# Three words for four in the candidate sums of a two-layer recurrence: a shorter scan and one matmul more per step

## The chip, the cores and the metric

The kernel runs on one core of one Trainium2 chip. The metric is the device time of one execution in microseconds; the median of the runs counts. A profiled execution gives the trace, and its own time is named beside its span. The engines are TensorE (PE; its weight loads are PEld), VectorE (DVE), ScalarE (ACT), GpSimd (POOL) and SyncE (SP).

## What is computed

Two recurrent layers of width 256 run over 512 steps for a batch of 8, each added to its input. The first is an LSTM, the second a gated unit; the change lies in the second, in `memory_state`:

```
# layer 0, per step
a = x_t @ Wx + b + h @ Wh
i, f, o = sigmoid(a[0:256]), sigmoid(a[256:512]), sigmoid(a[512:768]);  g = tanh(a[768:1024])
c = f * c + i * g;   h = o * tanh(c);   x1_t = x_t + h
# layer 1, per step
hidden, output = split(sigmoid(concat([x1_t, h]) @ w_W + w_b))
memory_state = x1_t @ wx_W + wx_b + hidden * (h @ wh_W + wh_b)
h = output * h + (1 - output) * tanh(memory_state);   out_t = x1_t + h
```

## The kernel before

Channels lie on the 128 partitions, in two halves (`K = 2`), so one step of one quantity is 16 values per partition: 2 halves of 8 batch rows. Every operand of a matmul is split into two fp16 parts, a high one and the low rest (`PART = 2`), both for the weights (`..._parts`, index `q` in `tile`) and for the moving values. A recurrent product thus has, for each half of the outputs, two weight parts by two input halves: eight matmuls in all per gate, each with a weight load of its own.

The work runs in slots, one per step t. The second layer runs twelve steps behind the first (`LAG`), as u = t - 12. Eight steps make a chunk (`CH`), and each quantity has a PSUM bank per chunk, two by turns: `b_i_hid`, `b_g_out`, `b_f_o`, `b_mem`. One bias matmul opens a bank; then the input products of a whole chunk are added in matmuls of 64 or 128 columns (`first_inputs`, `second_inputs`), and in each step the recurrent products (`recurrent`, `recurrent_input`). The code places these input matmuls by hand, a few per slot, ahead of the second layer's recurrent products and behind them. The order on each engine is the order in the code; engines wait on semaphores.

TensorE's slot is: the first half of the i products (they wait for `h0_high`, VectorE's L418), then f (waits for `h0_ready`, L432), g, the rest of i, o (waits for `z_f`), input matmuls, then hid (waits for `h1_ready`, L377), out and the candidate's recurrent product into `b_mem`, and the rest of the slot's input matmuls. The second slot of a chunk (`tt == 1`) places the input products of `b_mem`: numbers 0 to 4 ahead of hid and 5 to 7 behind the candidate.

The high and low product columns stand apart in PSUM. For most gates VectorE adds them by a reduction over two (`add_parts`, L322: `z_f`, `z_g`, `z_o`, `z_hid`, `z_out`). For `memory_state` a scan does it, together with the product by `hidden`: for each value the bank holds four words side by side, two recurrent ones (`s_cand`, parts 0 and 1) and two input ones (`s_mem`, parts 0 and 1). With the factors 0, 1, hidden, 1 (`hid_fours`) the scan `state = factor * state + term` leaves the result in every fourth element of `mem` (L436), from which ScalarE takes the tanh (L306). The bias matmul of `b_mem` writes every second word. An input matmul of `b_mem` reads both parts of a value from `x1_parts`, where they are neighbours, and writes both into neighbouring words; POOL fills `x1_parts`.

VectorE's slot ends: `z_hid`, L418, L425, `z_out`, L432, the scan L436, L440; the next slot begins with `z_f`.

Of the kernel before, what the change touches and what calls it, by code (L numbers as in the profile page):

```python
# [5 lines left out]
def recurrent_layers(nc, x, state0, wx0, wh0, wx1, wh1, biases, out):  # L6
# [29 lines left out]
    with ctx:  # L36
        def sb(name, shape, dt=F32):
            return ctx.enter_context(nc.sbuf_tensor(name, shape, dt))
# [20 lines left out]
        chosen = sb("chosen", [P, NG * CH * S], F16)  # L59
        cond = sb("cond", [P, S])  # L60


        XRING, X1RING = 8, 4
        x_parts = sb("x_parts", [P, XRING, HC, K, PART, B], F16)
        x1_parts = sb("x1_parts", [P, X1RING, HC, K, B, PART], F16)
        h0_parts = sb("h0_parts", [P, K, PART, B], F16)
        h1_parts = sb("h1_parts", [P, K, PART, B], F16)

# [12 lines left out]
        cell = sb("cell", [P, 2 * S])  # L81
        t_cell = sb("t_cell", [P, S])

        hid_fours = sb("hid_fours", [P, 4 * S])
        mem = sb("mem", [P, 4 * S])
        keep_pairs = sb("keep_pairs", [P, 2 * S])
        mix_pairs = sb("mix_pairs", [P, 2 * S])

# [18 lines left out]
        s_hid = [t[:, SPAN:3 * SPAN].rearrange("p (q t m b) -> p t m q b", q=PART, t=CH, m=K) for t in b_ih]  # L107
        s_g, s_out = section(b_gu, 0), section(b_gu, 1)
        s_f, s_o = section(b_fo, 0), section(b_fo, 1)
        terms = [t[:, :].rearrange("p (t m b two q) -> p t m q b two", t=CH, m=K, two=2, q=PART) for t in b_mem]  # L110
        s_cand, s_mem = [t[:, :, :, :, :, 0] for t in terms], [t[:, :, :, :, :, 1] for t in terms]

        def terms_of(par, tt):
            return b_mem[par][:, 4 * S * tt:4 * S * (tt + 1)]

        dma_x0, dma_x, dma_small = sem("dma_x0"), sem("dma_x"), sem("dma_small")
        dma_w = {n: sem("dma_" + n) for n in WCOLS}
# [46 lines left out]
        def even(t):  # L164
            return t[:, :].rearrange("p (s two) -> p s two", two=2)[:, :, 0]

        def fourth(t, n):
            return t[:, :].rearrange("p (s four) -> p s four", four=4)[:, :, n]

        def halves(t):  # L170
            return t.rearrange("p (k b) -> p k b", k=K)
# [17 lines left out]
        @block.gpsimd  # L189
        def _(pool):  # L190
            pool.memset(full[:, :], VS).then_inc(full_set, 1)
            pool.wait_ge(full_set, 1)
            for at in (0, LOW):
                pool.affine_select(out=unit[at:at + LOW, :], in_=full[at:at + LOW, :], compare_op=ALU.is_equal, fill=0.0,
                                   base=0, pattern=[[-1, NB]], channel_multiplier=1).then_inc(unit_ready, 1)
            pool.wait_ge(unit_ready, 2)
            pool.memset(i_pairs[:, :], 0.0)
            pool.memset(keep_pairs[:, :], 0.0)
            for n, factor in enumerate((0.0, 1.0, 0.0, 1.0)):
                ins = pool.memset(fourth(hid_fours, n), factor)  # L200
            ins.then_inc(factors_zero, 1)

            def x_part(par, q):
                return x_parts[:, par, :, :, q].rearrange("p t k b -> p (t k) b")

            def x1_part(par, q):
                return x1_parts[:, par, :, :, :, q].rearrange("p t k b -> p (t k) b")

            def batches(c):
                return chunk(c).rearrange("p (n b) -> p n b", b=B)  # L210

            def calm(t):
                if t - LAG >= 0:
                    pool.wait_ge(z_out_ready, min(t - LAG + 1, STEPS))


            def x_scale(c):
                pool.tensor_scalar_mul(chunk(c), chunk(c), VS).then_inc(x_up, 1)  # L220

            def x_parts_of(c):
                pool.wait_ge(x_up, c + 1)
                pool.tensor_copy(x_part(c % XRING, 0), batches(c)).then_inc(x_hi, 1)
                pool.wait_ge(x_hi, c + 1)
                pool.tensor_tensor(x_part(c % XRING, 1), batches(c), x_part(c % XRING, 0), ALU.subtract).then_inc(x_split, 1)

            AHEAD, LATE = 6, LAG // HC
            pool.wait_ge(dma_x0, 16)
            for c in range(AHEAD):  # L230
                x_scale(c)
                x_parts_of(c)
            for c in range(CHUNKS + LATE):
                if (c + AHEAD) * HC == FIRST:
                    pool.wait_ge(dma_x, 16)
                t = c * HC + HC - 1
                if c < CHUNKS:
                    pool.wait_ge(h0_whole, (c + 1) * HC)
                    calm(t)
                    pool.tensor_tensor(chunk(c), h0_all[:, c % 2 * HC:c % 2 * HC + HC].rearrange("p t s -> p (t s)"),  # L240
                                       chunk(c), ALU.add).then_inc(x1_sum, 1)
                    pool.wait_ge(x1_sum, c + 1)
                    pool.tensor_copy(x1_part(c % X1RING, 0), batches(c)).then_inc(x1_hi, 1)
                    calm(t + 1)
                    pool.wait_ge(x1_hi, c + 1)
                    pool.tensor_tensor(x1_part(c % X1RING, 1), batches(c), x1_part(c % X1RING, 0), ALU.subtract).then_inc(x1_split, 1)
                if c + AHEAD < CHUNKS:
                    x_scale(c + AHEAD)
                    calm(t + 2)
                    x_parts_of(c + AHEAD)  # L250
                n = c - LATE
                if 0 <= n:
                    pool.wait_ge(h1_whole, (n + 1) * HC)
                    calm(t + 3)
                    pool.wait_ge(x1_down, n + 1)
                    first = (n * HC + LAG) % RING
                    pool.tensor_tensor(chunk(n).rearrange("p (t s) -> p t s", t=HC), h1_all[:, first:first + HC, :, 1],
                                       chunk(n).rearrange("p (t s) -> p t s", t=HC), ALU.add).then_inc(out_ready, 1)
                if 0 <= n + 1 < CHUNKS:
                    pool.wait_ge(x1_split, n + 2)  # L260
                    pool.tensor_scalar_mul(chunk(n + 1), chunk(n + 1), 1 / VS).then_inc(x1_down, 1)

        @block.scalar
        def _(act):
# [15 lines left out]
            def slot(t):  # L280
# [17 lines left out]
                    act.activation(t_cell[:, :], odd(cell), ACT.Tanh).then_inc(cell_tanh, 1)  # L298
                if 0 <= u:
                    act.wait_ge(z_hid_ready, u + 1)  # L300
                    act.activation(fourth(hid_fours, 2), z_hid[:, :], ACT.Sigmoid, scale=1 / ACC).then_inc(mem_terms, 1)  # L301

                    act.wait_ge(z_out_ready, u + 1)
                    act.activation(odd(keep_pairs), z_out[:, :], ACT.Sigmoid, scale=-1 / ACC).then_inc(keep_ready, 1)  # L304
                    act.wait_ge(mem_ready, u + 1)
                    act.activation(even(mix_pairs), fourth(mem, 3), ACT.Tanh, scale=-1 / ACC).then_inc(mix_terms, 1)  # L306

            for t in range(SLOTS):
                slot(t)
# [2 lines left out]
        def _(dve):  # L312
# [67 lines left out]
            def slot(t):  # L380
# [52 lines left out]
                                    ALU.subtract).then_inc(h0_ready, 1)  # L433
                if l1:
                    dve.wait_ge(mem_terms, 2 * u + 2)
                    V.tensor_tensor_scan(out=mem[:, :], data0=hid_fours[:, :], data1=terms_of(par1, uu),  # L436
                                         initial=0.0, op0=ALU.mult, op1=ALU.add).then_inc(mem_ready, 1)

                    dve.wait_ge(keep_ready, u + 1)
                    V.scalar_tensor_tensor(out=odd(mix_pairs), in0=odd(keep_pairs), scalar=1.0,  # L440
                                           in1=h1_all[:, (t - 1) % RING, :, 1], op0=ALU.subtract,
                                           op1=ALU.mult).then_inc(mix_terms, 1)
# [6 lines left out]
        def _(pe):  # L449
# [16 lines left out]
                bias_mm(b_fo[par][:, 0:2 * SPAN], 4, 2, True)  # L466

            def biases_mem(par):
                bias_mm(b_mem[par][:, :].rearrange("p (n q) -> p n q", q=PART)[:, :, 0], 6, 2, True)

            PER = PART * K * K
            X = 5 * PER
# [23 lines left out]
            def second_inputs(c, lo, hi):  # L496
# [1 line left out]
                    return  # L498
                par = c % 2
                at = c * CH // HC % X1RING  # L500
                inputs = x1_parts[:, at:at + CH // HC].rearrange("p c t k b q -> p (c t) k b q")
                if lo == 0:
                    if c == 0:
                        pe.wait_ge(lo_ready["wx1"], 2 * K)
                    pe.wait_ge(x1_split, (c + 1) * CH // HC)
                for n in range(lo, hi):
                    sums, tiles = ((s_mem, MEM), (s_hid, HID), (s_out, OUT))[n // PER]
                    j, q, k = n // (PART * K) % K, n // K % PART, n % K
                    o, values = sums[par][:, :, j], inputs[:, :, k]

                    if sums is s_mem:
                        o = o.rearrange("p t q b -> p t b q")
                    else:
                        values = values.rearrange("p t b q -> p t q b")
                    mm(o, tile("wx1", q, k, tiles[j]), values)


            def recurrent(sums, tt, tiles, matrix, h, twice=True):
# [29 lines left out]
            def slot(t):  # L548
# [22 lines left out]
                if c <= FULL:  # L571
# [3 lines left out]
                        biases_i_hid(other)  # L575
                        biases_mem(other)
                    if tt == 1:
                        second_inputs(c - 1, 0, 5)
                    if tt == 2:
                        biases_g_out(other)  # L580
                        second_inputs(c - 1, 8, 12)
                    if tt == 3:
                        second_inputs(c - 1, 15, 21)
                if c + 1 < FULL:
                    if tt == 4:
                        biases_f_o(other)
# [28 lines left out]

                if c <= FULL:
                    if tt == 1:
                        second_inputs(c - 1, 5, 8)
                    if tt == 2:
                        second_inputs(c - 1, 12, 15)  # L620
                    if tt == 3:
                        second_inputs(c - 1, 21, 24)
                if c + 1 < FULL:
                    if tt == 0:
                        first_inputs(c + 1, 0, 5)
# [45 lines left out]
```

## Time and profile before

| | |
|---|---|
| median of 3 runs | 1186.57 us (1186.19 to 1186.58) |
| profiled execution | 1186.96 us, its span 1185.2 us |
| granted TensorE clock, mean over the span | 0.987 |
| busy: PE, DVE, ACT, POOL | 1163.2, 1001.2, 769.5, 320.6 us |
| matmuls | 37235 |
| input matmuls of `b_mem` | 512, of 128 columns |
| scans L436 | 512, of 64 elements |

Busy time of TensorE is counted from a matmul's start to its modelled end. Matmuls overlap: a 32-column matmul has a duration of 176 ns, and eight of them can start within 0.2 us. How long TensorE is held by a group is therefore read from the starts of the group and of the next one, and a duration is used to compare two shapes or two output layouts.

### The profile page before, as it was taken

Reading aid. Unit: us, or ns where it says so; the run is one execution under the profiler, and the core shown is the slowest. Engines: PE = TensorE matmul, PEld = TensorE weight load, DVE = VectorE, ACT = ScalarE, POOL = GpSimd, SP = SyncE. Lnnn points to the kernel's source line nnn. Section 1 sums busy time; section 2 is a strip of 40 time slices with the busy share of each in tenths; the row PEclk is TensorE's granted clock in tenths of the full one; section 3 lists DMA queues with packets and bytes.
Section 4 is the critical chain, followed back from the end, with each engine's and each line's share of the span. In section 5 each row is a group of like instructions: output and inputs, shape, how many; then the busy total and the mean of one; then the engine's idle time right before and its main releaser. Section 6 shows DMA issues by size and latency. Waiting matters only on the chain.

```text
span 1185.2 us, 88163 instructions
## 1 busy us (share of the span) xinstructions
PE 1163.2 (98%) x37235; PEld 1122.2 (95%) x37235; DVE 1001.2 (84%) x7723; ACT 769.5 (65%) x4109; POOL 320.6 (27%) x1037
## 2 busy tenths in 40 slices
PE   5999999999999999999999999999999999999997
PEld 5899999999999999999999999999999999999996
DVE  7788888888888888888888888888888888888885
ACT  4566666666666666666666666666666666666662
POOL 4222222222222222222222222222222222222210
PEclk9999999999999999999999999999999999999996
DMA  6000000000000000000000000000000000000000
GB/s 268 4 10 4 10 9 9 9 9 5 9 10 9 10 9 5 9 10 9 9 10 5 10 9 10 9 9 6 9 10 9 10 9 6 9 9 9 10 9 7
DMA packets 6076, 17.72 MB, mean 15 GB/s; under 512 B 784, under 2 KB 4912, under 8 KB 5296
## 3 DMA queue, kind: packets, MB, share of 16 engines
q1 hardware_dynamic: 5472, 12.06, 2.7%
q8 instruction: 292, 4.78, 1.7%
q14 instruction: 104, 0.85, 0.2%
q10 hardware_dynamic: 208, 0.02, 0.0%
HBM read 7.89 MB, written 4.19 MB: 10 GB/s over the span
## 4 chain that ended last, share of the span: by engine, by line
PE 96%; DVE 2%; ACT 1%; DMA 0%; issue 0%; ACTq 0%; POOLq 0%; DVEq 0%
PE b_i_hid L451 32%; PE b_f_o L451 27%; PE b_g_out L451 23%; PE b_mem L451 14%; DMA bias<-biases 0%; DVE mem L436 0%; DVE h_all L367 0%; ACT mix_pairs L306 0%; DVE h_parts L377 0%; DVE h_parts L373 0%; ACT hid_fours L301 0%; DVE z_hid L322 0%; ACT o_gate L296 0%; DVE z_o L322 0%; DVE wh_parts L318 0%
## 5 line engine op out<-in xcount | busy, mean ns | idle before, releaser
L451 PE MATMUL b_i_hid<-h_parts,wh_parts 128*128 128x16 f16 (+2 forms) x12288 | 542.1, 172 | 9.9 <-DVE h_parts L377 5.2
L451 PEld LDWEIGHTS b_i_hid<-h_parts,wh_parts 128*128 128x128 f16 x12288 | 427.5, 96 | 46.0 <-DVE h_parts L377 23.0
L451 PE MATMUL b_f_o<-h_parts,wh_parts 128*128 128x32 f16 (+1 forms) x8192 | 374.2, 177 | 0.0
L451 PE MATMUL b_g_out<-h_parts,wh_parts 128*128 128x32 f16 (+1 forms) x8192 | 359.1, 175 | 0.0
L451 PEld LDWEIGHTS b_g_out<-h_parts,wh_parts 128*128 128x128 f16 x8192 | 277.5, 96 | 0.1
L451 PEld LDWEIGHTS b_f_o<-h_parts,wh_parts 128*128 128x128 f16 x8192 | 273.2, 96 | 2.2
L451 PE MATMUL b_mem<-h_parts,wh_parts 128*128 128x32 f16 (+1 forms) x4096 | 198.9, 190 | 0.0
L322 DVE TENSOR_REDUCE z_hid<-b_i_hid 128x16 f32<-128x32 f32 x512 | 98.1, 192 | 119.0 <-PE b_i_hid L451 119.0
L301 ACT ACTIVATE hid_fours<-z_hid 128x16 f32<-128x16 f32 x512 | 118.4, 231 | 117.4 <-DVE z_hid L322 117.4
L289 ACT ACTIVATE f_gate<-z_f 128x16 f32<-128x16 f32 x512 | 110.9, 217 | 119.3 <-DVE z_f L322 119.1
L296 ACT ACTIVATE o_gate<-z_o 128x16 f32<-128x16 f32 x512 | 110.4, 216 | 100.0 <-DVE z_o L322 99.7
L306 ACT ACTIVATE mix_pairs<-mem 128x16 f32<-128x16 f32 x512 | 118.5, 231 | 51.3 <-DVE mem L436 2.6
L451 PEld LDWEIGHTS b_mem<-h_parts,wh_parts 128*128 128x128 f16 x4096 | 149.3, 97 | 0.2
L436 DVE TENSOR_TENSOR_SCAN mem<-hid_fours,b_mem 128x64 f32<-128x64 f32 x512 | 146.9, 287 | 1.3
L322 DVE TENSOR_REDUCE z_f<-b_f_o 128x16 f32<-128x32 f32 x512 | 98.0, 191 | 47.4 <-PE b_f_o L451 3.0
L304 ACT ACTIVATE keep_pairs<-z_out 128x16 f32<-128x16 f32 x512 | 111.6, 218 | 18.6
L451 PE MATMUL b_i_hid<-x_parts,wx_parts 128*128 128x64 f16 (+1 forms) x1536 | 121.5, 202 | 0.0
L367 DVE TENSOR_TENSOR_SCAN h_all<-keep_pairs,mix_pairs 128x32 f32<-128x32 f32 x512 | 110.1, 215 | 2.8 <-ACT mix_pairs L306 2.8
L298 ACT ACTIVATE t_cell<-cell 128x16 f32<-128x16 f32 x512 | 110.9, 217 | 0.0
L411 DVE TENSOR_TENSOR_SCAN cell<-i_pairs,cell_terms_at 128x32 f32<-128x32 f32 x512 | 110.3, 216 | 0.0
L451 PE MATMUL b_f_o<-x_parts,wx_parts 128*128 128x128 f16 x1024 | 110.1, 220 | 0.0
L294 ACT ACTIVATE cell_terms_at<-z_g 128x16 f32<-128x16 f32 x512 | 107.0, 209 | 0.0
(61 smaller groups left out, 1866.0 us busy)
## 6 DMA issues: line engine op xcount, KB each, us to landing
out<-xs SPq DMA_DIRECT2D x32, 128.0 KB, 1.7
xs<-x SPq DMA_DIRECT2D x1, 3840.0 KB, 20.0
stage<-wx SPq DMA_DIRECT2D x1, 1024.0 KB, 5.7
stage<-wh SPq DMA_DIRECT2D x1, 1024.0 KB, 7.7
stage<-wx SPq DMA_DIRECT2D x1, 768.0 KB, 9.1
stage<-wh SPq DMA_DIRECT2D x1, 768.0 KB, 10.5
xs<-x SPq DMA_DIRECT2D x1, 256.0 KB, 2.8
bias<-biases ACTq DMA_DIRECT2D x2, 8.0 KB, 4.6
```

The costliest lines, as they stand in the source:

```text
L289: act.activation(f_gate[:, :], z_f[:, :], ACT.Sigmoid, scale=1 / ACC).then_inc(f_ready, 1)
L294: act.activation(even(cell_terms_at), z_g[:, :], ACT.Tanh, scale=1 / ACC).then_inc(cell_terms, 1)
L296: act.activation(o_gate[:, :], z_o[:, :], ACT.Sigmoid, scale=1 / ACC)
L298: act.activation(t_cell[:, :], odd(cell), ACT.Tanh).then_inc(cell_tanh, 1)
L301: act.activation(fourth(hid_fours, 2), z_hid[:, :], ACT.Sigmoid, scale=1 / ACC).then_inc(mem_terms, 1)
L304: act.activation(odd(keep_pairs), z_out[:, :], ACT.Sigmoid, scale=-1 / ACC).then_inc(keep_ready, 1)
L306: act.activation(even(mix_pairs), fourth(mem, 3), ACT.Tanh, scale=-1 / ACC).then_inc(mix_terms, 1)
L322: V.tensor_reduce(halves(z[:, :]), sums.rearrange("p m q b -> p m b q"), AX.X, ALU.add).then_inc(done, 1)
L367: V.tensor_tensor_scan(out=h1_all[:, (u + LAG) % RING].rearrange("p s two -> p (s two)"), data0=keep_pairs[:, :], data1=mix_pairs[:, :], i ...
L411: V.tensor_tensor_scan(out=cell[:, :], data0=i_pairs[:, :], data1=cell_terms_at[:, :], initial=0.0, op0=ALU.mult, op1=ALU.add).then_inc(ce ...
L436: V.tensor_tensor_scan(out=mem[:, :], data0=hid_fours[:, :], data1=terms_of(par1, uu), initial=0.0, op0=ALU.mult, op1=ALU.add).then_inc(me ...
L451: return nc.tensor.matmul(o, w, rhs, start=start, stop=True, skip_group_check=True)
```

## The change

The bank `b_mem` holds three words per value instead of four: the two recurrent parts and one word to which both parts of the input product are added. It uses 384 of the bank's 512 words. The scan runs over 48 elements with the factors 0, 1, hidden (`hid_threes`). An input matmul now reads one part at a time, so that the eight of 128 columns per chunk become sixteen of 64; each column lands three words from the one before it. The recurrent products land three words apart too, where it was four. The bias matmul still has 256 columns, into words 0 and 2 of each three. `x1_parts` is laid out by part, `[.., K, PART, B]`, so that the parts of a value are no longer neighbours. The numbers in the hand-placed order follow: 0 to 9 and 10 to 15 in the second slot of a chunk, and the rest is shifted by eight.

```diff
-        x1_parts = sb("x1_parts", [P, X1RING, HC, K, B, PART], F16)
+        x1_parts = sb("x1_parts", [P, X1RING, HC, K, PART, B], F16)
...
-        hid_fours = sb("hid_fours", [P, 4 * S])
-        mem = sb("mem", [P, 4 * S])
+        hid_threes = sb("hid_threes", [P, 3 * S])
+        mem = sb("mem", [P, 3 * S])
...
-        terms = [t[:, :].rearrange("p (t m b two q) -> p t m q b two", t=CH, m=K, two=2, q=PART) for t in b_mem]
-        s_cand, s_mem = [t[:, :, :, :, :, 0] for t in terms], [t[:, :, :, :, :, 1] for t in terms]
+        terms = [t[:, 0:3 * SPAN].rearrange("p (t m b three) -> p t m three b", t=CH, m=K, three=3) for t in b_mem]
+        s_cand, s_mem = [t[:, :, :, 0:PART] for t in terms], [t[:, :, :, PART] for t in terms]
...
-            for n, factor in enumerate((0.0, 1.0, 0.0, 1.0)):
-                ins = pool.memset(fourth(hid_fours, n), factor)
+            for n, factor in enumerate((0.0, 1.0, 0.0)):
+                ins = pool.memset(third(hid_threes, n), factor)
...
-                    V.tensor_tensor_scan(out=mem[:, :], data0=hid_fours[:, :], data1=terms_of(par1, uu),
+                    V.tensor_tensor_scan(out=mem[:, :], data0=hid_threes[:, :], data1=terms_of(par1, uu),
...
-                bias_mm(b_mem[par][:, :].rearrange("p (n q) -> p n q", q=PART)[:, :, 0], 6, 2, True)
+                bias_mm(b_mem[par][:, 0:3 * SPAN].rearrange("p (n three) -> p n three", three=3)[:, :, 0:3:2], 6, 2, True)
...
                 for n in range(lo, hi):
-                    sums, tiles = ((s_mem, MEM), (s_hid, HID), (s_out, OUT))[n // PER]
+                    if n < 2 * PER:
+                        j, q, k, part = n // PER, n // (K * PART) % PART, n // PART % K, n % PART
+                        mm(s_mem[par][:, :, j], tile("wx1", q, k, MEM[j]), inputs[:, :, k, part])
+                        continue
+                    sums, tiles = ((s_hid, HID), (s_out, OUT))[n // PER - 2]
...
                     if tt == 1:
-                        second_inputs(c - 1, 0, 5)
+                        second_inputs(c - 1, 0, 10)
...
                     if tt == 1:
-                        second_inputs(c - 1, 5, 8)
+                        second_inputs(c - 1, 10, 16)
```

On TensorE the slot that changes is the second of a chunk. In the names of the next two lists the number behind a tile tells the layer (`h0_parts`, `h1_parts`) or the bank of the two (`b_mem0`, `b_mem1`). Before, from the last i products to the next slot's f products:

```order
L451 MATMUL b_i_hid0<-h0_parts,wh0_parts 128x2x8 x8
L451 MATMUL b_f_o0<-h0_parts,wh0_parts 128x2x2x8 x8
L451 MATMUL b_mem1<-x1_parts,wx1_parts 128x8x8x2 x5
L451 MATMUL b_i_hid0<-h1_parts,wh1_parts 128x2x2x8 x8
L451 MATMUL b_g_out0<-h1_parts,wh1_parts 128x2x2x8 x8
L451 MATMUL b_mem0<-h1_parts,wh1_parts 128x2x2x8 x8
L451 MATMUL b_mem1<-x1_parts,wx1_parts 128x8x8x2 x3
L451 MATMUL b_i_hid0<-h0_parts,wh0_parts 128x2x8 x8
L451 MATMUL b_f_o0<-h0_parts,wh0_parts 128x2x2x8 x8
```

and in the changed kernel at the same place:

```order
L450 MATMUL b_i_hid0<-h0_parts,wh0_parts 128x2x8 x8
L450 MATMUL b_f_o0<-h0_parts,wh0_parts 128x2x2x8 x8
L450 MATMUL b_mem1<-x1_parts,wx1_parts 128x8x8 x10
L450 MATMUL b_i_hid0<-h1_parts,wh1_parts 128x2x2x8 x8
L450 MATMUL b_g_out0<-h1_parts,wh1_parts 128x2x2x8 x8
L450 MATMUL b_mem0<-h1_parts,wh1_parts 128x2x2x8 x8
L450 MATMUL b_mem1<-x1_parts,wx1_parts 128x8x8 x6
L450 MATMUL b_i_hid0<-h0_parts,wh0_parts 128x2x8 x8
L450 MATMUL b_f_o0<-h0_parts,wh0_parts 128x2x2x8 x8
```

Five input matmuls ahead of hid became ten and three behind the candidate became six, each of half the columns; nothing else moved there.

On VectorE the place is the end of every slot, from `z_out` to the next slot's `z_f`. Before:

```order
L322 TENSOR_REDUCE z_out<-b_g_out1 128x16
L432 TENSOR_TENSOR h0_parts<-h0_all,h0_parts 128x2x8
L436 SCALAR_TENSOR_TENSOR mem<-hid_fours,b_mem1 128x64
L440 SCALAR_TENSOR_TENSOR mix_pairs<-keep_pairs,h1_all 128x16
L322 TENSOR_REDUCE z_f<-b_f_o1 128x16
```

and in the changed kernel:

```order
L321 TENSOR_REDUCE z_out<-b_g_out1 128x16
L431 TENSOR_TENSOR h0_parts<-h0_all,h0_parts 128x2x8
L435 SCALAR_TENSOR_TENSOR mem<-hid_threes,b_mem1 128x48
L439 SCALAR_TENSOR_TENSOR mix_pairs<-keep_pairs,h1_all 128x16
L321 TENSOR_REDUCE z_f<-b_f_o1 128x16
```

The scan (listed here under the instruction that it is built from) is shorter by 16 elements; the order is the same, and every line number is one lower.

## Rows read from the trace of the kernel before

**Rows 1.** Page, part 1: busy time, share of the span, instructions.
```profile
PE 1163.2 (98%) x37235; PEld 1122.2 (95%) x37235; DVE 1001.2 (84%) x7723; ACT 769.5 (65%) x4109; POOL 320.6 (27%) x1037
```

**Rows 2.** Windows: length, busy per engine, granted clock, DMA share, GB/s.
```profile
60.00:1150.00 1090.00, 1089.62 (x35445) 1055.90 (x35442) 935.38 (x7336) 727.06 (x3913) 297.47 (x965) 1.00 0.03 9
```

**Rows 3.** Timeline, VectorE: start, duration, instruction, idle before and releaser.
```profile
601.23 0.19 DVE L322 TENSOR_REDUCE z_hid<-b_i_hid 128x16 f32<-128x32 f32 x1 [0.23 <-PE b_i_hid L451]
...
605.68 0.19 DVE L322 TENSOR_REDUCE z_hid<-b_i_hid 128x16 f32<-128x32 f32 x1 [0.23 <-PE b_i_hid L451]
...
616.83 0.19 DVE L322 TENSOR_REDUCE z_hid<-b_i_hid 128x16 f32<-128x32 f32 x1 [0.23 <-PE b_i_hid L451]
```

**Rows 4.** Timeline of one second slot of a chunk, TensorE and VectorE.
```profile
604.95 0.44 PE L451 MATMUL b_mem<-x_parts,wx_parts 128*128 128x128 f16 x5
...
605.05 0.18 DVE L377 SCALAR_TENSOR_TENSOR h_parts<-h_all,h_parts 128x16 f16<-128x16 f32 x1
...
605.28 0.36 PE L451 MATMUL b_i_hid<-h_parts,wh_parts 128*128 128x32 f16 x8
...
605.50 0.35 PE L451 MATMUL b_g_out<-h_parts,wh_parts 128*128 128x32 f16 x8
...
605.70 0.39 PE L451 MATMUL b_mem<-h_parts,wh_parts 128*128 128x32 f16 x8
...
605.92 0.33 PE L451 MATMUL b_mem<-x_parts,wx_parts 128*128 128x128 f16 x3
...
606.08 0.17 DVE L432 TENSOR_TENSOR h_parts<-h_all,h_parts 128x16 f16<-128x16 f32 x1
606.09 0.35 PE L451 MATMUL b_i_hid<-h_parts,wh_parts 128*128 128x16 f16 x8
...
606.31 0.36 PE L451 MATMUL b_f_o<-h_parts,wh_parts 128*128 128x32 f16 x8
...
606.71 0.19 DVE L322 TENSOR_REDUCE z_f<-b_f_o 128x16 f32<-128x32 f32 x1
```

**Rows 5.** Groups by shape, TensorE: count | busy us, mean ns of one | idle before.
```profile
L451 PE MATMUL b_g_out<-h_parts,wh_parts 128*128 128x32 f16 x7080 | 311.1, 176 | 0.0
...
L451 PE MATMUL b_mem<-h_parts,wh_parts 128*128 128x32 f16 x3496 | 172.4, 193 | 0.0
...
L451 PE MATMUL b_f_o<-x_parts,wx_parts 128*128 128x128 f16 x1024 | 110.1, 220 | 0.0
...
L451 PE MATMUL b_i_hid<-x_parts,wx_parts 128*128 128x64 f16 x1024 | 61.7, 194 | 0.0
L451 PE MATMUL b_i_hid<-x_parts,wx_parts 128*128 128x128 f16 x512 | 59.8, 219 | 0.0
L451 PE MATMUL b_mem<-x_parts,wx_parts 128*128 128x128 f16 x512 | 50.1, 221 | 0.0
...
L451 PE MATMUL b_mem<-chosen,bias_rows 128*128 128x256 f16 x65 | 25.0, 385 | 0.0
L451 PE MATMUL b_g_out<-chosen,bias_rows 128*128 128x256 f16 x66 | 18.3, 277 | 0.0
```

**Rows 6.** Groups by shape, VectorE: the same columns, with the releaser of idle time.
```profile
L436 DVE TENSOR_TENSOR_SCAN mem<-hid_fours,b_mem 128x64 f32<-128x64 f32 x512 | 146.9, 287 | 1.3
...
L411 DVE TENSOR_TENSOR_SCAN cell<-i_pairs,cell_terms_at 128x32 f32<-128x32 f32 x512 | 110.3, 216 | 0.0
...
L322 DVE TENSOR_REDUCE z_f<-b_f_o 128x16 f32<-128x32 f32 x512 | 98.0, 191 | 47.4 <-PE b_f_o L451 3.0
```

**Rows 7.** Timeline, TensorE: seven 64-column matmuls and what follows them.
```profile
616.09 0.36 PE L451 MATMUL b_i_hid<-x_parts,wx_parts 128*128 128x64 f16 x7
616.29 0.28 PE L451 MATMUL b_f_o<-x_parts,wx_parts 128*128 128x128 f16 x2
```

**Rows 8.** Timeline, TensorE: a bias matmul of `b_mem` and its successor.
```profile
32.71 0.38 PE L451 MATMUL b_mem<-chosen,bias_rows 128*128 128x256 f16 x1
32.88 0.35 PE L451 MATMUL b_i_hid<-x_parts,wx_parts 128*128 128x64 f16 x5
```

More of the change, by code:

```diff
@@ L109, in recurrent_layers @@
         s_f, s_o = section(b_fo, 0), section(b_fo, 1)
-        terms = [t[:, :].rearrange("p (t m b two q) -> p t m q b two", t=CH, m=K, two=2, q=PART) for t in b_mem]
-        s_cand, s_mem = [t[:, :, :, :, :, 0] for t in terms], [t[:, :, :, :, :, 1] for t in terms]
+        terms = [t[:, 0:3 * SPAN].rearrange("p (t m b three) -> p t m three b", t=CH, m=K, three=3) for t in b_mem]
+        s_cand, s_mem = [t[:, :, :, 0:PART] for t in terms], [t[:, :, :, PART] for t in terms]
         def terms_of(par, tt):
-            return b_mem[par][:, 4 * S * tt:4 * S * (tt + 1)]
+            return b_mem[par][:, 3 * S * tt:3 * S * (tt + 1)]
         dma_x0, dma_x, dma_small = sem("dma_x0"), sem("dma_x"), sem("dma_small")
@@ L165, in even, with third @@
             return t[:, :].rearrange("p (s two) -> p s two", two=2)[:, :, 0]
-        def fourth(t, n):
-            return t[:, :].rearrange("p (s four) -> p s four", four=4)[:, :, n]
+        def third(t, n):
+            return t[:, :].rearrange("p (s three) -> p s three", three=3)[:, :, n]
         def halves(t):
@@ L206, in x1_part @@
             def x1_part(par, q):
-                return x1_parts[:, par, :, :, :, q].rearrange("p t k b -> p (t k) b")
+                return x1_parts[:, par, :, :, q].rearrange("p t k b -> p (t k) b")
             def batches(c):
@@ L300, in slot @@
                     act.wait_ge(z_hid_ready, u + 1)
-                    act.activation(fourth(hid_fours, 2), z_hid[:, :], ACT.Sigmoid, scale=1 / ACC).then_inc(mem_terms, 1)
+                    act.activation(third(hid_threes, 2), z_hid[:, :], ACT.Sigmoid, scale=1 / ACC).then_inc(mem_terms, 1)
                     act.wait_ge(z_out_ready, u + 1)
@@ L305, in slot @@
                     act.wait_ge(mem_ready, u + 1)
-                    act.activation(even(mix_pairs), fourth(mem, 3), ACT.Tanh, scale=-1 / ACC).then_inc(mix_terms, 1)
+                    act.activation(even(mix_pairs), third(mem, 2), ACT.Tanh, scale=-1 / ACC).then_inc(mix_terms, 1)
             for t in range(SLOTS):
@@ L500, in second_inputs @@
                 at = c * CH // HC % X1RING
-                inputs = x1_parts[:, at:at + CH // HC].rearrange("p c t k b q -> p (c t) k b q")
+                inputs = x1_parts[:, at:at + CH // HC].rearrange("p c t k q b -> p (c t) k q b")
                 if lo == 0:
@@ L506, in second_inputs @@
                 for n in range(lo, hi):
-                    sums, tiles = ((s_mem, MEM), (s_hid, HID), (s_out, OUT))[n // PER]
-                    j, q, k = n // (PART * K) % K, n // K % PART, n % K
[L509 to L515, printed above, removed]
+                    if n < 2 * PER:
[3 more added lines that the diff above has]
+                    sums, tiles = ((s_hid, HID), (s_out, OUT))[n // PER - 2]
+                    j, q, k = n // (PART * K) % K, n // K % PART, n % K
+                    mm(sums[par][:, :, j], tile("wx1", q, k, tiles[j]), inputs[:, :, k])
             def recurrent(sums, tt, tiles, matrix, h, twice=True):
@@ L577, in slot @@
                     if tt == 1:
-                        second_inputs(c - 1, 0, 5)
+                        second_inputs(c - 1, 0, 10)
                     if tt == 2:
                         biases_g_out(other)
-                        second_inputs(c - 1, 8, 12)
+                        second_inputs(c - 1, 16, 20)
                     if tt == 3:
-                        second_inputs(c - 1, 15, 21)
+                        second_inputs(c - 1, 23, 29)
                 if c + 1 < FULL:
@@ L617, in slot @@
                     if tt == 1:
-                        second_inputs(c - 1, 5, 8)
+                        second_inputs(c - 1, 10, 16)
                     if tt == 2:
-                        second_inputs(c - 1, 12, 15)
+                        second_inputs(c - 1, 20, 23)
                     if tt == 3:
-                        second_inputs(c - 1, 21, 24)
+                        second_inputs(c - 1, 29, 32)
                 if c + 1 < FULL:
```

## The prediction

> **What bounds the kernel now.** I read the busy shares first, then the windows, then the timeline of one step, and last the groups by shape. TensorE is busy 98% of the span [rows 1] at the full granted clock, the 2.4 GHz level, from 60 to 1150 us [rows 2], which looks like a kernel that has no room for one matmul more. The timeline corrects that. The second layer's reduction `z_hid` starts at 601.23, two steps on at 605.68 and five more on at 616.83 us [rows 3]: (616.83 - 601.23) / 7 = 2.229 us a step, though the input matmuls that fill the steps differ in number and size. So the period is that of a chain that passes through every step, and TensorE waits in it twice.
>
> The chain, in the step that the change touches [rows 3, 4]: `z_f` on VectorE, the gate on ScalarE, then VectorE's L404 and L377 (the low half of the second layer's state, 605.05 + 0.18 = 605.23), then TensorE's eight `b_i_hid` matmuls at 605.28, which release `z_hid` at 605.68. Behind `z_hid` in VectorE's order stand L418, L425, `z_out` and L432 (606.08 + 0.17 = 606.25), which releases TensorE's eight `b_f_o` at 606.31, and these release the next `z_f` at 606.71. What TensorE does between is filler: five 128-column input matmuls ahead of `b_i_hid` and three behind `b_mem`. Two gaps are left, and both follow from the rows' starts:
> - Ahead of `b_i_hid`: the five start at 604.95 and at 55.5 ns each (the three run from 605.92 to 606.09, 57 ns each by rounded starts) are through at 605.23; `b_i_hid` starts at 605.28, and its eight take 0.22 us where an undisturbed group takes 0.20 (`b_g_out`, 605.50 to 605.70). Gap 0.05 + 0.02 = about 75 ns unrounded.
> - Ahead of `b_f_o`: eight `b_i_hid` from 606.09 at 25 ns end at 606.29; `b_f_o` starts at 606.31 and loses about 10 ns in the group. Gap about 30 ns.
>
> **The change part by part.** *The scan.* It reads 48 elements instead of 64. A scan takes 287 ns at 64 and 216 ns at 32 [rows 6], so 251 at 48: 36 ns saved in each of 512 steps, 18.4 us of VectorE time. It lies behind L432, off the chain just told: VectorE next does L440 and then waits for TensorE's `b_f_o`. Ahead of `z_f` it idles 47.4 us in 512 steps, 93 ns each [rows 6]; the 36 ns join that idle. ScalarE's `mix_pairs` comes earlier, but VectorE uses it only behind `z_f`. On the path: 0. If that cover were gone it would gain up to 18.4 us (a rival below); a loss is excluded, since nothing is added.
>
> *The input matmuls of `b_mem`.* Eight of 128 columns per chunk of eight steps become sixteen of 64, all in the second step of a chunk: 5 to 10 ahead of `b_i_hid`, 3 to 6 behind the recurrent `b_mem`. By columns this is free: a 64-column matmul that writes neighbouring words runs at 0.20 us / 7 = 28.6 ns [rows 7], so sixteen take 458 ns and eight of 128 took 444. What decides is where the columns land. Before, a value and its low part went into neighbouring words, and such matmuls are as quick as any of that size: 221 ns against 220 for `b_f_o` [rows 5]. After, every column stands three words from the next. The trace shows what single words cost at steps of two and four. The 256-column bias of `b_mem`, every second word, takes 385 ns against 277 for `b_g_out` in neighbouring words: 108 more, 0.42 ns a column. The 32-column recurrent `b_mem`, every fourth word, takes 193 against 176: 17 more, 0.53 a column [rows 5]; eight of these start 0.22 us before what follows, 27.5 ns each, where `b_g_out` needs 25 [rows 4]. For 64 columns the excess is 64 x 0.42 to 0.53 = 27 to 34 ns on 28.6: 55.5 to 62.6 ns each. I take 55.5, from the wider row, which is also twice the 27.5 of the 32-column group. Below: behind one strided bias the next matmul starts 0.17 us later (32.71 to 32.88 [rows 8]) where 256 x 0.83 = 213 ns were due, so up to 42 ns per group may be hidden in the pipeline.
>
> The Trainium skill, in "PSUM — Partial Sum Buffer", section "Specifications (TRN2)", gives 8-byte cachelines and says that "any non-contiguous AP slows matmuls significantly". By that rule a step of three words is as slow as the others and the forecast below stands; the trace agrees for steps two and four, no row of it shows three, and without the slowing the sum would be the first rival's.
>
> So ahead of `b_i_hid` 10 x 55.5 - 5 x 55.5 = 278 ns are added, of which the 75 of the gap are hidden: 203 on the path. Behind it 6 x 55.5 - 3 x 55.5 = 167, less 30: 137. Together 340 ns a chunk. Both gaps are on the chain, and what is late at `b_i_hid` makes `z_hid`, L418, L432 and the next step late by as much; no later step has room to win it back, since each takes 2.229 us with waits only on the chain. Queued behind the late `b_i_hid` are `b_g_out`, `b_mem` and the next step's matmuls, which shift as one. The step occurs with both layers running for t = 17, 25 to 505: 62 times. 62 x 0.340 = 21.1 us. At t = 9 the second layer is not running and at t = 513 the first is not; I count these at nothing.
>
> *Edits at nothing.* The recurrent `b_mem` moves from a step of four words to three: if as slow, 0; if at full rate, 8 x 4 ns fewer ahead of `b_f_o`, which waits for L432 anyway. The bias of `b_mem` goes to words 0, 2, 3, 5, 6 and on: between 277 and 385 ns, and what follows it waits for L377 in that step, so 0; dearer is excluded, as every column now already has a word of its own. The `x1_parts` layout: a 128-column matmul takes 219 ns on the interleaved layout (`b_i_hid`) and 220 on the plain one (`b_f_o`) [rows 5], and no wait of TensorE on POOL's copies appears.
>
> The sum: the profiled execution took 1186.96 us around a span of 1185.2, 0.39 above the median of the runs, 1186.57. 1186.96 + 21.1 = 1208.1, or **1207.7 us** on the median.
>
> **The rivals.** *A step of three words runs at full rate* (not slower). The rows fit another reading: even and odd words taken by two halves that alternate. Steps of two and four always hit one half, a pair hits both, and so does a step of three. Then ten matmuls take 286 ns against 278, inside the 75 ns gap, six 172 against 167, inside the 30: 1186.6. It turns on nothing but the parity; the rows cannot tell it from the other, which only asks that neighbours go together and is the simpler.
> *The delay is caught up.* If the chain through `b_i_hid` were not the binding one, a late step would be followed by shorter ones: 1186.6. Against it: `z_hid` waits for TensorE by 0.23 us in each of the steps shown [rows 3].
> *The scan is on the path and the columns are cheap* (faster). Place: `z_f`; price 36 ns x 512; from the point where VectorE has no idle time ahead of `z_f`: 1186.6 - 18.4 = 1168.2. Against it: the 93 ns of idle time. A part of it may hold in some steps: up to some us.
> *The gaps hide nothing and the price is 62.6*: (16 x 62.6 - 444) x 62 = 34.6 us, 1221; it needs both ends at once.
>
> **How the numbers follow.** Forecast 0.84, full rate 0.10, caught up 0.02, faster 0.03, dearest 0.01. Within the forecast: with 42 ns hidden in each group, (340 - 84) x 62 = 15.9 us, 1202.4, and a little less if a price is rounded up; with 59 ns each, 56 ns a chunk more, (340 + 56) x 62 = 24.6, 1211, with room to 1213 for the first and last chunks. The range is 1201 to 1213 and leaves out about 0.2: the other cases and the ends. A measurement here tells about 0.2% from no change, 2.4 us; so slower 0.85, same 0.12, faster 0.03.
>
> **What would show it.** Right: `b_mem` inputs of 64 columns at 221 to 229 ns mean instead of the 194 of the 64-column row before [rows 5], starts about 55 ns apart, and one step in eight of about 2.57 us among steps of 2.23; the scan near 251 ns with the idle time ahead of `z_f` up by 36. Wrong: 64-column matmuls at 194 ns and 28 ns apart with all steps at 2.23 us, which is the first rival; a long step with short ones behind it is the second; steps all shorter, `z_f` without idle time ahead of it, the third.

## The result, and the profile after

| | before | changed |
|---|---|---|
| median of 5 runs | 1186.31 us | 1207.43 us (1207.19 to 1209.42) |
| ratio to before, 95% interval | | 1.0183 [1.0172, 1.0194] |
| profiled execution, its span | 1186.96 us, 1185.2 us | 1209.42 us, 1207.7 us |

The change makes the kernel 1.8% slower, 21.1 us by the medians; 1207.7 us was forecast. The busy shares say nothing of it. Page, part 1, of the changed kernel (busy time, share of the span, instructions), where TensorE has the 98% of [rows 1], and the window of [rows 2], where the granted clock is 1.00 as before:

```profile
PE 1184.1 (98%) x37747; PEld 1148.1 (95%) x37747; DVE 997.1 (83%) x7723; ACT 761.9 (63%) x4109; POOL 316.0 (26%) x1036
```

```profile
60.00:1150.00 1090.00, 1090.00 (x35248) 1061.33 (x35246) 913.15 (x7195) 705.75 (x3838) 289.35 (x952) 1.00 0.03 8
```

The starts of `z_hid` show where the time went, as in [rows 3]. Timeline of VectorE, changed kernel (start, duration, instruction, idle time before it and its releaser, which is what ended that idle time):

```profile
613.02 0.19 DVE L321 TENSOR_REDUCE z_hid<-b_i_hid 128x16 f32<-128x32 f32 x1 [0.23 <-PE b_i_hid L450]
...
615.25 0.19 DVE L321 TENSOR_REDUCE z_hid<-b_i_hid 128x16 f32<-128x32 f32 x1 [0.23 <-PE b_i_hid L450]
...
617.68 0.19 DVE L321 TENSOR_REDUCE z_hid<-b_i_hid 128x16 f32<-128x32 f32 x1 [0.43 <-PE b_i_hid L450]
...
620.05 0.19 DVE L321 TENSOR_REDUCE z_hid<-b_i_hid 128x16 f32<-128x32 f32 x1 [0.23 <-PE b_i_hid L450]
...
622.29 0.19 DVE L321 TENSOR_REDUCE z_hid<-b_i_hid 128x16 f32<-128x32 f32 x1 [0.23 <-PE b_i_hid L450]
```

From 613.02 to 615.25 is an ordinary step of 2.23 us. The next `z_hid` comes after 2.43, with 0.43 us of waiting for TensorE instead of 0.23: 0.20 us late, the work added ahead of it. The one after that comes after 2.37: 0.14 late, the work added behind. Then 2.24, an ordinary step again and no shorter one: nothing is won back. 0.20 + 0.14 = 0.34 us in one step of eight.

The matmuls of that step, in the timeline of the changed kernel, against [rows 4]:

```profile
616.74 0.72 PE L450 MATMUL b_mem<-x_parts,wx_parts 128*128 128x64 f16 x10
...
616.84 0.17 DVE L376 SCALAR_TENSOR_TENSOR h_parts<-h_all,h_parts 128x16 f16<-128x16 f32 x1
...
617.26 0.38 PE L450 MATMUL b_i_hid<-h_parts,wh_parts 128*128 128x32 f16 x8
...
617.50 0.35 PE L450 MATMUL b_g_out<-h_parts,wh_parts 128*128 128x32 f16 x8
...
617.70 0.39 PE L450 MATMUL b_mem<-h_parts,wh_parts 128*128 128x32 f16 x8
...
617.92 0.50 PE L450 MATMUL b_mem<-x_parts,wx_parts 128*128 128x64 f16 x6
...
618.08 0.17 DVE L431 TENSOR_TENSOR h_parts<-h_all,h_parts 128x16 f16<-128x16 f32 x1
...
618.23 0.38 PE L450 MATMUL b_i_hid<-h_parts,wh_parts 128*128 128x16 f16 x8
...
618.46 0.35 PE L450 MATMUL b_f_o<-h_parts,wh_parts 128*128 128x32 f16 x8
```

The second layer's state was ready at 616.84 + 0.17 = 617.01, and `b_i_hid` started at 617.26; before, it followed L377 by 0.05 us. L431 ended at 618.25, and `b_f_o` started at 618.46; before, 0.06 us. In this one step TensorE binds, in both places. The groups by shape of the changed kernel give the size (count | busy us, mean ns of one | idle before and releaser), against [rows 5, 6]:

```profile
L450 PE MATMUL b_mem<-h_parts,wh_parts 128*128 128x32 f16 x3496 | 172.4, 193 | 0.0
...
L435 DVE TENSOR_TENSOR_SCAN mem<-hid_threes,b_mem 128x48 f32<-128x48 f32 x512 | 128.4, 251 | 1.2
...
L321 DVE TENSOR_REDUCE z_f<-b_f_o 128x16 f32<-128x32 f32 x512 | 98.2, 192 | 57.2 <-PE b_f_o L450 18.5
...
L450 PE MATMUL b_mem<-x_parts,wx_parts 128*128 128x64 f16 x1024 | 79.5, 247 | 0.0
...
L450 PE MATMUL b_i_hid<-x_parts,wx_parts 128*128 128x64 f16 x1024 | 61.5, 194 | 0.0
...
L450 PE MATMUL b_mem<-chosen,bias_rows 128*128 128x256 f16 x65 | 21.3, 327 | 0.0
```

Two groups of 64-column matmuls stand apart here: 194 ns into neighbouring words, 247 into every third; that the place alone makes the difference is shown by the second experiment. Ten of the second kind hold TensorE from 616.74 to 617.26 and, since the first `b_i_hid` behind them is pushed too (0.24 us to `b_g_out` instead of the 0.22 of [rows 4]), somewhat longer. Timelines of single instants tell the ten apart: the first by itself, then the four that run from the second on, then the last three.

```profile
616.74 0.22 PE L450 MATMUL b_mem<-x_parts,wx_parts 128*128 128x64 f16 x1
...
616.77 0.41 PE L450 MATMUL b_mem<-x_parts,wx_parts 128*128 128x64 f16 x4
...
617.10 0.36 PE L450 MATMUL b_mem<-x_parts,wx_parts 128*128 128x64 f16 x3
```

The second starts 0.03 us behind the first, and from the second to the eighth it is 0.33 us, 55 ns each.

### The profile page after: what moved, and what is told of

Same layout as the page of the kernel before. It is cut to its first block, busy times and chain, and to the rows that moved or that the text cites. A ratio compares the mean times of both kernels' runs of the same rounds, so it can differ in the third digit from the quotient of the medians.

```text
span 1207.7 us, 89186 instructions
## 1 busy us (share of the span) xinstructions
PE 1184.1 (98%) x37747; PEld 1148.1 (95%) x37747; DVE 997.1 (83%) x7723; ACT 761.9 (63%) x4109; POOL 316.0 (26%) x1036
## 4 chain that ended last, share of the span: by engine, by line
PE 96%; DVE 2%; ACT 1%; issue 0%; DMA 0%; ACTq 0%; POOLq 0%; DVEq 0%
PE b_i_hid L450 32%; PE b_f_o L450 27%; PE b_g_out L450 22%; PE b_mem L450 16%; DMA bias<-biases 0%; DVE h_all L366 0%; DVE mem L435 0%; DVE h_parts L372 0%; ACT mix_pairs L305 0%; DVE h_parts L376 0%; ACT o_gate L295 0%; ACT hid_threes L300 0%; DVE z_hid L321 0%; DVE z_f L321 0%; DVE z_o L321 0%
## 5 line engine op out<-in xcount | busy, mean ns | idle before, releaser
L450 PEld LDWEIGHTS b_i_hid<-h_parts,wh_parts 128*128 128x128 f16 x12288 | 433.3, 96 | 42.9 <-DVE h_parts L376 23.4
L300 ACT ACTIVATE hid_threes<-z_hid 128x16 f32<-128x16 f32 x512 | 114.6, 224 | 131.3 <-DVE z_hid L321 131.3
L305 ACT ACTIVATE mix_pairs<-mem 128x16 f32<-128x16 f32 x512 | 115.0, 225 | 30.7 <-DVE mem L435 0.4
L435 DVE TENSOR_TENSOR_SCAN mem<-hid_threes,b_mem 128x48 f32<-128x48 f32 x512 | 128.4, 251 | 1.2
L256 POOL TENSOR_TENSOR xs<-h_all,xs 128x64 f32<-128x64 f32 x128 | 41.3, 322 | 251.4 <-issue 233.6
```

Of the source, the lines that this page charges most:

```text
L300: act.activation(third(hid_threes, 2), z_hid[:, :], ACT.Sigmoid, scale=1 / ACC).then_inc(mem_terms, 1)
L305: act.activation(even(mix_pairs), third(mem, 2), ACT.Tanh, scale=-1 / ACC).then_inc(mix_terms, 1)
L435: V.tensor_tensor_scan(out=mem[:, :], data0=hid_threes[:, :], data1=terms_of(par1, uu), initial=0.0, op0=ALU.mult, op1=ALU.add).then_inc(m ...
L450: return nc.tensor.matmul(o, w, rhs, start=start, stop=True, skip_group_check=True)
```

## The experiments

The theory: a column that is written without a neighbour costs TensorE a write of its own, whatever the step, and in the one step of a chunk where sixteen such matmuls stand, what the two gaps don't hide goes onto the chain; the scan is off the chain. Ratios are to the kernel before, run on the same chip.

**Four words again, sixteen matmuls kept.** The changed kernel, with only the three words undone (the bias matmul writes every second word again):

```diff
-        terms = [t[:, 0:3 * SPAN].rearrange("p (t m b three) -> p t m three b", t=CH, m=K, three=3) for t in b_mem]
-        s_cand, s_mem = [t[:, :, :, 0:PART] for t in terms], [t[:, :, :, PART] for t in terms]
+        terms = [t[:, :].rearrange("p (t m b four) -> p t m four b", t=CH, m=K, four=4) for t in b_mem]
+        s_cand, s_mem = [t[:, :, :, 0:PART] for t in terms], [t[:, :, :, PART:] for t in terms]
...
-            for n, factor in enumerate((0.0, 1.0, 0.0)):
+            for n, factor in enumerate((0.0, 1.0, 0.0, 1.0)):
...
-                        mm(s_mem[par][:, :, j], tile("wx1", q, k, MEM[j]), inputs[:, :, k, part])
+                        mm(s_mem[par][:, :, j, part], tile("wx1", q, k, MEM[j]), inputs[:, :, k, part])
```

> The changed kernel with four words per value again: the scan runs over 64 elements, the sixteen 64-column input matmuls stay, and each writes its part into a word of its own, every fourth word. Theory (a column that has no neighbour beside it costs a write of its own, whatever the step; the scan is off the path): 64-column b_mem inputs about 247 ns long and 56 ns apart as in the changed kernel, one step in eight of 2.58 us, scan 287 ns, 1207.4 us within 2. Rival 1 (a step of three words is the costly one): 194 ns, 28 ns apart, 1186.5. Rival 2 (the shorter scan did save its 36 ns a step and hid a larger loss): 1207.4 + 18.4 = 1225.8.

Measured: 1.0177 [1.016, 1.0194], the same loss as the changed kernel's. Its groups by shape and its `z_hid` in the timeline:

```profile
L435 DVE TENSOR_TENSOR_SCAN mem<-hid_threes,b_mem 128x64 f32<-128x64 f32 x512 | 146.7, 287 | 1.3
...
L450 PE MATMUL b_mem<-x_parts,wx_parts 128*128 128x64 f16 x1024 | 78.6, 245 | 0.0
```

```profile
561.07 0.19 DVE L321 TENSOR_REDUCE z_hid<-b_i_hid 128x16 f32<-128x32 f32 x1 [0.23 <-PE b_i_hid L450]
...
563.51 0.19 DVE L321 TENSOR_REDUCE z_hid<-b_i_hid 128x16 f32<-128x32 f32 x1 [0.43 <-PE b_i_hid L450]
...
565.88 0.19 DVE L321 TENSOR_REDUCE z_hid<-b_i_hid 128x16 f32<-128x32 f32 x1 [0.23 <-PE b_i_hid L450]
```

245 ns at a step of four and 247 at three: the step's parity does not matter. The first rival of the prediction, a step of three at full rate, had fallen with the 247 already. The scan is back at 287 ns and the long step is the same, 2.44 and 2.37 us between the starts: the shorter scan had not covered a larger loss.

**Sixteen matmuls side by side.** The changed kernel, with the input matmuls of `b_mem` writing into the quarter of the bank that is free, each of them 64 words in runs of eight neighbours; the input product is left out of `memory_state`:

```diff
-        s_cand, s_mem = [t[:, :, :, 0:PART] for t in terms], [t[:, :, :, PART] for t in terms]
+        s_cand = [t[:, :, :, 0:PART] for t in terms]
+        s_mem = [t[:, 3 * SPAN:].rearrange("p (t m b) -> p t m b", t=CH, m=K) for t in b_mem]
```

> The changed kernel, but the sixteen input matmuls of b_mem write neighbouring words of the bank's unused quarter; the input product therefore stays out of memory_state. Everything else, the scan of 48 too, is as in the changed kernel. Theory (the place of the columns is the cost, not the number of matmuls): 194 ns, 28 ns apart, ten of them take 286 ns inside the gap of 75, all steps near 2.23 us, 1186.4 within 1.5. Rival (eight matmuls more per chunk, each with a weight load, are the cost): unchanged against the changed kernel, 1207.4.

Measured: 1.0006 [0.9997, 1.0016], no loss that can be measured. Its group:

```profile
L451 PE MATMUL b_mem<-x_parts,wx_parts 128*128 128x64 f16 x1024 | 51.2, 194 | 0.0
```

As many matmuls and weight loads as in the changed kernel, and 194 ns each. Eight matmuls more per chunk cost nothing that can be measured; the place of their columns in PSUM makes the loss.

**One part of the input.** The changed kernel without the low part of the second layer's input in `memory_state`, so that eight matmuls of 64 columns stand where eight of 128 stood, and the scan stays short:

```diff
                         j, q, k, part = n // PER, n // (K * PART) % PART, n // PART % K, n % PART
+                        if part:
+                            continue
                         mm(s_mem[par][:, :, j], tile("wx1", q, k, MEM[j]), inputs[:, :, k, part])
```

> The changed kernel without the low part of the second layer's input in memory_state: eight 64-column input matmuls of b_mem per chunk, every third word, five ahead and three behind; the scan of 48 stays. Theory: eight at 56 ns hold TensorE as long as the eight 128-column ones did, and the scan is off the path: 1186.4 within 1.5, all steps near 2.23 us, idle time ahead of z_f up by some 36 ns a step against the kernel before. Rival (the shorter scan is worth something once the matmuls cost nothing more): up to 18.4 us less, 1168.

Measured: 0.9995 [0.9985, 1.0004]. So the short scan alone is worth nothing that can be measured. But the idle time ahead of `z_f` did not grow by 36 ns a step, which was expected. Groups by shape:

```profile
L439 DVE SCALAR_TENSOR_TENSOR mix_pairs<-keep_pairs,h_all 128x16 f32<-128x16 f32 x512 | 98.5, 192 | 4.5
...
L321 DVE TENSOR_REDUCE z_f<-b_f_o 128x16 f32<-128x32 f32 x512 | 98.2, 192 | 48.3 <-PE b_f_o L450 3.7
...
L450 PE MATMUL b_mem<-x_parts,wx_parts 128*128 128x64 f16 x512 | 49.8, 241 | 0.0
```

48.3 us against 47.4 in [rows 6]. The timeline tells where the time went; first this kernel, then the kernel before at the same place (VectorE and ScalarE):

```profile
600.82 0.25 DVE L435 TENSOR_TENSOR_SCAN mem<-hid_threes,b_mem 128x48 f32<-128x48 f32 x1
600.83 0.22 ACT L303 ACTIVATE keep_pairs<-z_out 128x16 f32<-128x16 f32 x1
601.08 0.21 DVE L439 SCALAR_TENSOR_TENSOR mix_pairs<-keep_pairs,h_all 128x16 f32<-128x16 f32 x1
...
601.36 0.19 DVE L321 TENSOR_REDUCE z_f<-b_f_o 128x16 f32<-128x32 f32 x1
```

```profile
601.72 0.29 DVE L436 TENSOR_TENSOR_SCAN mem<-hid_fours,b_mem 128x64 f32<-128x64 f32 x1
601.73 0.22 ACT L304 ACTIVATE keep_pairs<-z_out 128x16 f32<-128x16 f32 x1
...
601.98 0.21 DVE L440 SCALAR_TENSOR_TENSOR mix_pairs<-keep_pairs,h_all 128x16 f32<-128x16 f32 x1
...
602.26 0.19 DVE L322 TENSOR_REDUCE z_f<-b_f_o 128x16 f32<-128x32 f32 x1
```

In both the step behind the scan starts 0.26 us after the scan, because it reads `keep_pairs`, which ScalarE finishes at 601.05 (before: 601.95). The scan shrank inside that wait: before, it still ran (to 602.01) when L440 started at 601.98; here it ends at 601.07 and L439 starts at 601.08. VectorE had two covers over those 36 ns, and the nearer one was ScalarE's.

**Five ahead, eleven behind.** The changed kernel with another split of the sixteen:

```diff
-                        second_inputs(c - 1, 0, 10)
+                        second_inputs(c - 1, 0, 5)
...
-                        second_inputs(c - 1, 10, 16)
+                        second_inputs(c - 1, 5, 16)
```

> The changed kernel with five of the sixteen input matmuls ahead of hid and eleven behind the candidate, instead of ten and six. Theory (two gaps, each hides only what is placed in it): ahead nothing is added, so the gap of 75 ns goes unused; behind 11 x 55.5 - 3 x 55.5 - 30 = 414 ns a chunk, 62 x 0.414 = 25.7 us, 1212.0 within 2, the long step near 2.64 us. Rival (only the sum of TensorE's work counts, wherever it stands): 1207.4.

Measured: 1.0212 [1.0197, 1.0228], 25.3 us by the medians on that chip (1213.54 against 1188.21), as the theory of two gaps has it; its interval does not touch that of the changed kernel. `z_hid` in its timeline:

```profile
562.72 0.19 DVE L321 TENSOR_REDUCE z_hid<-b_i_hid 128x16 f32<-128x32 f32 x1 [0.23 <-PE b_i_hid L450]
...
564.95 0.19 DVE L321 TENSOR_REDUCE z_hid<-b_i_hid 128x16 f32<-128x32 f32 x1 [0.23 <-PE b_i_hid L450]
...
567.60 0.19 DVE L321 TENSOR_REDUCE z_hid<-b_i_hid 128x16 f32<-128x32 f32 x1 [0.23 <-PE b_i_hid L450]
...
569.83 0.19 DVE L321 TENSOR_REDUCE z_hid<-b_i_hid 128x16 f32<-128x32 f32 x1 [0.23 <-PE b_i_hid L450]
```

The `z_hid` with five matmuls ahead of it is on time (2.23 us) and the next is 0.42 late (2.65): the work that is moved behind finds only the small gap there, and the larger one stays empty.

**Pairs that begin at an odd word.** The kernel before, with the two input parts in words 1 and 2 of the four instead of 2 and 3; the factors stay, so the sum is another:

```diff
-        terms = [t[:, :].rearrange("p (t m b two q) -> p t m q b two", t=CH, m=K, two=2, q=PART) for t in b_mem]
-        s_cand, s_mem = [t[:, :, :, :, :, 0] for t in terms], [t[:, :, :, :, :, 1] for t in terms]
+        terms = [t[:, :].rearrange("p (t m b four) -> p t m four b", t=CH, m=K, four=4) for t in b_mem]
+        s_cand, s_mem = [t[:, :, :, 0:4:3] for t in terms], [t[:, :, :, 1:3] for t in terms]
```

> The kernel before with four words per value in another order: the recurrent parts in words 0 and 3, the two input parts in words 1 and 2. The eight 128-column input matmuls still write neighbours, but each pair begins at an odd word. The factors of the scan stay, so memory_state is another sum than the reference's. Theory drawn from the changed kernel's bias matmul, 327 ns where only every second pair of neighbours begins at an even word (one write takes an aligned pair of words): no pair is taken in one write, 128 columns take 107 ns instead of 55.5; ahead 5 x 107 - 278 - 75 = 182 ns, behind 3 x 107 - 167 - 30 = 124, 62 x 0.306 = 19.0 us more than before. Rival (neighbours go together wherever they begin): 221 ns, 55 ns apart, no change.

Measured: 1.0174 [1.0157, 1.0191], 20.5 us by the medians (1207.95 against 1187.41); the 19.0 expected lie inside the interval. Its group:

```profile
L451 PE MATMUL b_mem<-x_parts,wx_parts 128*128 128x128 f16 x512 | 77.9, 308 | 0.0
```

308 ns where the same matmuls took 221 [rows 5]. Being neighbours is not enough: the two words must begin at an even one. The changed kernel's bias, from which the expectation was drawn, fits too, 327 ns between the 277 and 385 of [rows 5]: it writes words 0, 2, 3, 5, 6, 8, 9, where (2, 3) and (8, 9) begin at an even word and (5, 6) doesn't, so four columns would take three writes. Of the 108 ns between pairs throughout and none, half should be left, 277 + 54 = 331. No row shows the writes themselves; one write for an aligned pair, and one for a column alone, is the reading that fits all these durations.

## Why the prediction was right, and where it was not

- *What bounds the kernel.* Right: the chain through `z_hid` and L432, with TensorE's two gaps in it. The unequal splits of the last-but-one experiment pay 25.3 us where the changed kernel pays 21.1, with the same matmuls; a kernel bound by TensorE's sum would not tell them apart.
- *The price of the input matmuls.* 55.5 ns apart was taken, from steps of two and four; the ten and six were forecast to add 203 and 137 ns and added 0.20 and 0.14 us. The Trainium skill's "PSUM — Partial Sum Buffer", section "Specifications (TRN2)", has cachelines of 8 bytes; the aligned pairs agree (308 against 221 ns). Its sentence that any non-contiguous pattern slows matmuls is wider than the rows: pairs at a step of four words lost nothing, 221 against 220. That row stood in [rows 5] when the prediction set the sentence against the single words alone; the measurement decides.
- *The durations forecast as a sign, 221 to 229 ns, missed.* 247 was measured. The step that failed is the reading of a duration's excess as the write time alone. Only the first of the ten above took 0.22 us. The second starts 0.03 us behind it, one matmul early, and from there on a duration holds a wait of about 27 ns for the one ahead as well as 27 of its own: 194 + 27 + 27 = 248. The spacing, on which the sum rests, was right: 55 ns from the second to the eighth.
- *Up to 42 ns per group hidden in the pipeline.* This was an end of the range only, and nothing of it was seen: the early start of a group's matmuls is paid back where the next group's first two start late (617.26 to 617.50 above).
- *The scan at 251 ns and 0 on the path.* Right in both, but the step "the 36 ns join that idle" ahead of `z_f` failed: L440 waits for ScalarE's `keep_pairs` anyway, and the 36 ns went into that wait. The groups of the kernel before show no idle time ahead of L440, since the scan was still running when it started.
- *The bias and the recurrent `b_mem`.* 0 on the path, as forecast, at 327 and 193 ns.
- *The rivals.* Full rate at a step of three fell with the changed kernel's own 247 ns and its late steps; the delay caught up fell with the 2.24 us step behind the long one; the scan on the path fell with the third experiment, whose interval leaves room for 1.8 us of the 18.4; gaps that hide nothing, at 1221 us, fell with 1207.43 and with the spacing of 55 ns instead of 62.6.

## What to carry to other kernels

Before columns and matmuls are counted, look at where a matmul's columns land: in this kernel 64 columns that stood alone held TensorE as long as 128 in aligned pairs, about 55 ns, so a layout that saves a reduction or a scan elsewhere can double a matmul's price. Find the chain before believing a busy share: with 98% busy TensorE still had two gaps, of about 75 and 30 ns in the step that was read, and what an edit costs is what those gaps don't hide, at each of the two places for itself. When an instruction is shortened, look at what its successor waits for, not at the next idle time that the groups list.

## What the runs showed of the hardware that was not expected

The even start of a pair was not expected: 128 columns in neighbouring pairs take 221 ns from an even word and 308 from an odd one, and the bias with every second pair aligned stands between (327, of 277 to 385). And a group of slowed matmuls shows longer durations than their write time, 247 ns where 194 + 27 was expected, because from the second on each starts one matmul early.
